# Attention stage: a raw buffer for each head weight, the first batch kept in SBUF, ctx split by column halves, and two of four output additions taken from VectorE

### What is the reference?

```python
q_hk = (hidden_q @ Wq.T).reshape(Bv, Sv, H, K)            # hidden_q = layernorm(x)
q_big = jnp.einsum('bshk,hkq->bshq', q_hk, w_kc_q)
q_big = _apply_rope(q_big, sin_q[None, :, None, :], cos_q[None, :, None, :])
kv_r = _apply_rope(kv_c, sin_k[None], cos_k[None])
q_r = jnp.einsum('bshq,hqr->bhsr', q_big, W_qr)
k_r = jnp.einsum('bld,hdr->bhlr', kv_r, W_kr)
attn = jax.nn.softmax(jnp.einsum('bhsr,bhlr->bhsl', q_r, k_r), axis=-1)
ctx_c = jnp.einsum('bhsl,bld->bhsd', attn, kv_r)
ctx_lat = jnp.einsum('bhsd,hkd->bhsk', ctx_c, w_kc_kv)
return ctx_lat.transpose(0, 2, 1, 3).reshape(Bv, Sv, H * K) @ Wo.T
```

### What does the change do?

Each head weight has a raw buffer of its own, and wq, wc and w1 of the next head are asked for together in the turn of batch 0, w2 in that of batch 1. ScalarE's high parts stand at other places in its order, and the low part of w2 goes to VectorE. The preparation works through the batches in the order 1, 2, 3, 0, so that batch 0's xs stays in SBUF, and it cuts wq and wc of head 0; some of its tables move into buffers that are filled later. ctx is copied out and cut in two halves of 256 columns. Of the four output tiles, the first two are scaled out of PSUM by ScalarE and added by GpSimd; VectorE keeps the other two, and their PSUM banks are dealt anew. The store of the top-k result and its tanh share one buffer.

```diff
-        xs = sb("xs1", [P, 2, 2, KT, SEQ], F32R)
+        ORDER = (1, 2, 3, 0)
+        other = sb("xs_other", [P, 2, KT, SEQ], F32R)
+        xs = (other, head0["xs"])
...
+            for b in ORDER:
...
+            sp.wait_ge(s_idx0h, 1)
+            sp.dma_start(head0["raw_q"], a["wq"][0]).then_inc(s_small, 16)
+            sp.dma_start(head0["raw_c"], a["wc"][0]).then_inc(s_small, 16)
...
-                sp.dma_start(a["xs"][n], xs[:, n % 2, :, :, :].rearrange("p c k t -> p (c k t)").bitcast(F32))\
+                sp.dma_start(a["xs"][ORDER[n]], xs[n % 2][:, :, :, :].rearrange("p c k t -> p (c k t)").bitcast(F32))\
...
+            pool.wait_ge(s_once, 4)
+            for w, raw in (("wq", "raw_q"), ("wc", "raw_c")):
+                pool.tensor_tensor(head0[w][:, 1, :], head0[raw], head0[w][:, 0, :], ALU.subtract)
...
+                if n == 0:
+                    act.wait_ge(s_rope, 6)
+                    weights(BATCH - 1)
+                    act.wait_ge(s_small, 144)
+                    for w, raw in (("wq", "raw_q"), ("wc", "raw_c")):
+                        act.activation(head0[w][:, 0, :], head0[raw], ACT.Copy).then_inc(s_once, 1)
...
-        xs = sb("xs", [P, 2, KT, SEQ], F32R)
-        raw = {m: sb("raw_" + m, [P, DIM]) for m in "ab"}
-        wq = sb("wq", [P, 2, KT * HK], F32R)
-        wc = sb("wc", [P, 2, 4 * P], F32R)
+        xs, wq, wc = (head0[m] for m in ("xs", "wq", "wc"))
+        raw = {"q": head0["raw_q"], "c": head0["raw_c"], "1": sb("raw_1", [P, D_CQ]), "2": sb("raw_2", [P, DIM])}
...
-        out_bank = (ps_t[2], ps_t[0], ps_t[1], ps_q)
+        out_bank = (*ps_t, ps_q)
...
-            load(raw["b"][:, :], a["wq"], 0, "b_in")
-            tokens(0, 0)
-            load(raw["a"][:, :], a["wc"], 0, "a_in")
+            load(raw["1"][:, :], a["w1"], 0, "w_in")
             sp.dma_start(rot[:, :, :], a["rot"]).then_inc(s["rot_in"], 16)
             replicate(0, 0)
-            sp.wait_ge(s["b_lo"], 1)
-            load(raw["b"][:, 0:D_CQ], a["w1"], 0, "b_in")
+            tokens(1, 1)
+            load(raw["2"][:, :], a["w2"], 0, "w2_in")
             load(aff[:, :], a["aff"], 0, "aff_in")
             replicate(0, 1)
-            tokens(1, 1)
...
-                    if b == 0:
-                        sp.wait_ge(s["a_lo"], h * 2 + 1)
+                    if b == 0 and more:
...
-                        load(raw["a"][:, :], a["w2"], h, "a_in")
-                        if more:
-                            need(sp, s["idx_cast"], h)
-                            stand(sp)
...
-                    if b == 1 and more:
-                        sp.wait_ge(s["b_lo"], h * 2 + 2)
-                        stand(sp)
-                        load(raw["b"][:, :], a["wq"], h + 1, "b_in")
-                    if b == 2 and more:
-                        sp.wait_ge(s["a_lo"], h * 2 + 2)
-                        stand(sp)
-                        load(raw["a"][:, :], a["wc"], h + 1, "a_in")
+                        load(idx[:, :], a["idx"], h + 1, "idx_in")
...
-                    if b == 3 and more:
-                        sp.wait_ge(s["b_lo"], h * 2 + 3)
+                        tokens(u + 2, (b + 2) % BATCH)
+                    if b == 0 and more:
+                        sp.wait_ge(s["w_lo"], h * 3 + 1)
                         stand(sp)
-                        load(raw["b"][:, 0:D_CQ], a["w1"], h + 1, "b_in")
-                    if b < 2 or more:
-                        tokens(u + 2, (b + 2) % BATCH)
+                        load(raw["q"][:, :], a["wq"], h + 1, "w_in")
+                        load(raw["c"][:, :], a["wc"], h + 1, "w_in")
+                        load(raw["1"][:, :], a["w1"], h + 1, "w_in")
+                    if b == 1 and more:
+                        sp.wait_ge(s["w2_lo"], h + 1)
+                        stand(sp)
+                        load(raw["2"][:, :], a["w2"], h + 1, "w2_in")
...
             def ctx_low(u):
-                pool.wait_ge(s["ctx_evac"], u * 2 + 2)
-                pool.tensor_tensor(ctx[:, 1, :], ctx_raw[:, :], ctx[:, 0, :], ALU.subtract).then_inc(s["ctx_lo"], 1)
-
-            low_part(wq, "b", 1)
-            low_part(wc, "a", 1)
+                for n in range(2):
+                    pool.wait_ge(s["ctx_evac"], u * 4 + 2 * n + 2)
+                    q = slice(n * 2 * P, (n + 1) * 2 * P)
+                    pool.tensor_tensor(ctx[:, 1, q], ctx_raw[:, q], ctx[:, 0, q], ALU.subtract).then_inc(s["ctx_lo"], 1)
+
+            def put_out(u, b):
+
+                for j in range(2):
+                    pool.wait_ge(s["o_copy"], u * 2 + j + 1)
+                    need(pool, s["o_put"], u * 2 - 6)
+                    xt = x_sb[:, b * SEQ_T + j, :]
+                    pool.tensor_tensor(xt, prod[:, 4 + j, :], xt, ALU.add).then_inc(s["o_put"], 1)
+
             ab_add(0)
             c_add(0)
-            low_part(w1, "b", 2)
...
-                    if b == 1:
-                        low_part(w2, "a", h * 2 + 2)
                     for t in range(QT):
                         query_low(u, t)
                     if not first:
                         ctx_low(u - 1)
                     if b == 3 and more:
-                        low_part(wq, "b", h * 2 + 3)
-                        low_part(wc, "a", h * 2 + 3)
-                        low_part(w1, "b", h * 2 + 4)
+                        low_part(wq, "q", h * 4 + 3)
+                        low_part(wc, "c", h * 4 + 4)
+                    if not first:
+                        put_out(u - 1, (b - 1) % 4)
...
-                act.activation(ctx_raw[:, :], ps_t[1][:, :], ACT.Copy).then_inc(s["ctx_evac"], 1)
-                act.activation(ctx[:, 0, :], ps_t[1][:, :], ACT.Copy).then_inc(s["ctx_evac"], 1)
+                for n in range(2):
+                    q = slice(n * 2 * P, (n + 1) * 2 * P)
+                    act.activation(ctx_raw[:, q], ps_t[1][:, q], ACT.Copy).then_inc(s["ctx_evac"], 1)
+                    act.activation(ctx[:, 0, q], ps_t[1][:, q], ACT.Copy).then_inc(s["ctx_evac"], 1)
+
+            def copy_out(u, b):
+
+                act.wait_ge(s["recip"], u + 1)
+                for j in range(2):
+                    act.wait_ge(s["o_full"], u * 4 + j + 1)
+                    need(act, s["o_put"], u * 2)
+                    act.activation(prod[:, 4 + j, :], out_bank[j][:, :], ACT.Copy, scale=rsum[:, b % 2, j:j + 1])\
+                        .then_inc(s["o_copy"], 1)
...
-            high_part(wq, "b", 1, "q_full", 0)
-            high_part(wc, "a", 1, "cc_full", 0)
-            high_part(w1, "b", 2, "qp_full", 0)
             evac_q(0)
+            high_part(w1, "1", "w", 16, "qp_full", 0)
...
-                    if b == 1:
-                        high_part(w2, "a", h * 2 + 2, "o_full", h * 16)
-                    if b == 3 and more:
-                        high_part(wq, "b", h * 2 + 3, "q_full", h * 4 + 4)
-                        high_part(wc, "a", h * 2 + 3, "cc_full", h * 8 + 8)
                     query_high(u, 0)
                     if not first:
                         evac_back(u - 1)
                     query_high(u, 1)
                     evac_lut(u)
                     query_high(u, 2)
+                    if b == 1:
+                        high_part(w2, "2", "w2", h * 16 + 16, "o_full", h * 16)
+                    if b == 3 and more:
+                        high_part(wq, "q", "w", h * 48 + 64, "q_full", h * 4 + 4)
+                        high_part(wc, "c", "w", h * 48 + 64, "cc_full", h * 8 + 8)
                     if not first:
                         evac_ctx(u - 1)
                     evac_qp(u)
-                    if b == 3 and more:
-                        high_part(w1, "b", h * 2 + 4, "qp_full", h * 4 + 4)
+                    if not first:
+                        copy_out(u - 1, (b - 1) % 4)
                     exps(u, b, (0, 1))
...
+                        need(act, s["aff_out"], h * 16)
+                        act.activation(kept[:, :], aff[:, :], ACT.Tanh, scale=0.5 * AFF_SCALE)\
...
+                    if b == 3 and more:
+                        high_part(w1, "1", "w", h * 48 + 64, "qp_full", h * 4 + 4)
...
-                if j < 3:
-
-                    need(pe, s["o_add"], u * 4 - 4 + (2, 3, 1)[j])
+                if j < 2:
+
+                    need(pe, s["o_copy"], u * 2 - 1 + j)
+                elif j == 2:
+                    need(pe, s["o_add"], u * 2 - 1)
...
                 if j == 0:
                     if b == 0:
-                        pe.wait_ge(s["a_lo"], h * 2 + 2)
-                    pe.wait_ge(s["ctx_lo"], u + 1)
+                        pe.wait_ge(s["w2_lo"], h + 1)
+                    pe.wait_ge(s["ctx_lo"], u * 2 + 1)
+                if j == 1:
+                    pe.wait_ge(s["ctx_evac"], u * 4 + 4)
+                if j == 2:
+                    pe.wait_ge(s["ctx_lo"], u * 2 + 2)
                 if j == 3:
-                    need(pe, s["o_add"], u * 4)
```

(188 more changed lines are left out.)

### Where does the old version spend its time?

The page is one execution under the profiler, slowest core; times in us unless marked ns, Lnnn a source line. Parts: engine busy times, 40 slices in busy tenths (PEclk is TensorE's granted clock), DMA queues, the critical chain, the costliest instruction groups (busy, mean ns, idle before and its releaser), DMA issues. The chain is left out here.

```text
span 2801.1 us, 48035 instructions
## 1 busy us (share of the span) xinstructions
PE 2467.6 (88%) x14872; PEld 1934.6 (69%) x14872; DVE 2061.3 (74%) x3444; ACT 1262.8 (45%) x2315; POOL 1412.3 (50%) x1225
## 2 busy tenths in 40 slices
PE   3658998889888988898889879999983999999997
PEld 1336666666666666666666658878773999999997
DVE  3348877888778878887878763666656888888885
ACT  2324444444444444444444433333322666666664
POOL 0034555455545554545455534434332777777774
PEclk7879999999999999999999989999996999999999
DMA  8686666677666667766766622001014999999996
GB/s 249 251 221 171 158 174 169 171 161 171 170 170 160 170 168 172 176 155 167 171 177 169 158 69 106 16 31 45 0 46 167 266 269 268 267 265 269 268 269 123
DMA packets 189337, 477.74 MB, mean 171 GB/s; under 512 B 46800, under 2 KB 66640, under 8 KB 180048
## 3 DMA queue, kind: packets, MB, share of 16 engines
q1 hardware_dynamic: 118496, 385.44, 50.5%
q0 software_dynamic: 28672, 67.13, 10.9%
q10 hardware_dynamic: 42096, 24.25, 3.0%
HBM read 396.63 MB, written 80.08 MB: 170 GB/s over the span
## 5 line engine op out<-in xcount | busy, mean ns | idle before, releaser
L556 POOL TENSOR_TENSOR qrot<-prod 128x512 f32<-128x512 f32 x128 | 162.3, 1291 | 505.9 <-DVE prod L906 505.9
L650 ACT ACTIVATE attn<-ps_s,nmax 128x512 f32<-128x512 f32 x256 | 175.2, 687 | 345.5 <-DVE nmax L922 345.5
L1652 POOL DMA_INDIRECT out<-y_e,rows x128 | 226.3, 1768 | 96.9 <-DMA out<-y_e,rows 43.2
L595 POOL TENSOR_TENSOR qcut<-qrot,qcut 128x512 fp32r<-128x512 f32 x192 | 255.5, 1360 | 0.0
L838 PE MATMUL ps_t<-attnT,kv 128*128 128x512 f32 x512 | 239.1, 610 | 0.7 <-ACT attnT L659 0.7
L952 DVE MAX8 top<-left 128x8 f32<-128x512 f32 x304 | 210.2, 691 | 19.8
L765 PE MATMUL ps_q<-xs,wq 128*128 128x512 f32 x768 | 189.2, 396 | 24.8 <-DMA xs<-via_xs 24.8
L954 DVE MATCH_REPLACE8 left<-top,left 128x512 f32<-128x512 f32 x288 | 194.8, 676 | 0.0
L765 PEld LDWEIGHTS ps_q<-xs,wq 128*128 128x128 f32 x768 | 147.2, 192 | 56.9 <-issue 24.3
L799 PE MATMUL ps_q<-qcut,w 128*128 128x512 f32 x576 | 174.8, 443 | 13.1 <-POOL qcut L595 11.7
L922 DVE TENSOR_REDUCE nmax<-ps_s 128x1 f32<-128x512 f32 x256 | 173.5, 686 | 14.5 <-PE ps_s L123 9.2
(11 more groups left out here) (240 smaller groups left out, 7441.6 us busy)
## 6 DMA issues: line engine op xcount, KB each, us to landing
xs<-via_xs SPq DMA_DIRECT2D x256, 512.0 KB, 6.3
idxr<-via_idxh SPq DMA_DIRECT2D x512, 132.0 KB, 5.3
raw_g<-in_w_gate SPq DMA_DIRECT2D x64, 512.0 KB, 6.1
raw_u<-in_w_up SPq DMA_DIRECT2D x64, 512.0 KB, 7.9
raw_d<-in_w_down SPq DMA_DIRECT2D x64, 512.0 KB, 5.7
idx<-in_idx SPq DMA_DIRECT2D x16, 528.0 KB, 7.9
via_xs<-xs SPq DMA_DIRECT2D x4, 2048.0 KB, 6.4
via_lutgu<-w_gu ACTq DMA_DIRECT2D x16, 352.0 KB, 3.1
```

What stands on the lines that cost most here:

```text
L556: pool.tensor_tensor(qrot[:, t, :], prod[:, 2 * t, :], prod[:, 2 * t + 1, :], ALU.add)\
L595: pool.tensor_tensor(qcut[:, 1, t, :], qrot[:, t, :], qcut[:, 0, t, :], ALU.subtract)\
L650: act.activation(attn[:, j, :], ps_s[j % 2][:, :], ACT.Exp, bias=nmax[:, b % 2, j:j + 1], accum_out=esum[:, b % 2, j:j + 1]).then_inc(s["e ...
L1652: pool.indirect_dma_start(a["acc"][:, :], bass.IndirectOffsetOnAxis(ap=rows[:, qq, n:n + 1], axis=0), y[:, qq % 2, n, :], None, compute_op ...
```

### How fast was the old version?

| what | before |
|---|---|
| time, median of 3 | 2804.39 us (2799.49 to 2809.17) |
| time of the profiled execution | 2802.86 us |
| its span | 2801.1 us |
| TensorE busy, whole span | 2467.6 us (88%) |
| VectorE busy | 2061.3 us (74%) |
| ScalarE busy | 1262.8 us (45%) |
| GpSimd busy | 1412.3 us (50%) |
| TensorE busy from 300 to 1300 us (attention) | 898.50 us of 1000 |
| VectorE, ScalarE, GpSimd busy there | 808.64, 446.02, 514.39 us |
| granted TensorE clock there | 0.97 |

### Faster or slower?

| what | before | after |
|---|---|---|
| time, median | 2803.27 us (2799.49 to 2809.17) | 2755.78 us (2754.48 to 2760.19) |
| TensorE busy, 300 to 1300 us | 898.50 us | 911.62 us |
| granted TensorE clock there | 0.97 | 0.96 |
| VectorE, ScalarE, GpSimd busy there | 808.64, 446.02, 514.39 us | 773.17, 516.90, 632.79 us |

The account below looks back on a forecast made before the run. TensorE was taken to set the pace in attention, with its idle time as the possible gain. Terms of 74 + 20 + 25 + 17 = 136 us led to a forecast of 2668 us, range 2635 to 2712.

Parts of the forecast that it names:

- TensorE sets the pace and its idle time is what can be won: Attention stage: TensorE is busy for most of each head, and the change can win only its idle time.
- The scores' wait behind the high part of w1: Once per head, scores wait for ScalarE's exponentials, held by w1's late load: 74 us, plus about 20 us of slow matmuls.
- the wait for ctx: TensorE's wait for GpSimd's low part of ctx: halves deliver first columns earlier, 0.4 us in 64 units, 25 us.
- The start: Start of attention: with batch 0 and its weights kept, the first projection and its copy start at once, 17 us.
- Moving two additions per unit from VectorE to ScalarE and GpSimd: Output additions: two VectorE passes per unit go; two ScalarE copies and two GpSimd adds have room; no separate gain counted.
- The strongest way to a slower end: ScalarE's two copies ahead of the exponentials: 2.4 us in 64 units costs 154 us, ending near 2820 us; slower 0.04.

### Why was the prediction wrong?

The forecast was 2668 us (2635 to 2712), from a sum of 136 us; measured were 2755.78 us, 47.5 us less than before. Faster was right, the amount was not: the gain is 1.7%, and a change under 2% is counted as none, to which the forecast gave a chance of 0.02.

The main cause: taking two additions per unit off VectorE, with the rest of the change, left 313 recorded instructions ahead of its loop over the heads where there had been 321, and at that place in VectorE's instruction stream each turn fetches its instructions again. VectorE's sequencer fell silent for 6.5 us after the loop's branch and again ahead of the first top-k maximum, 8.3 us of idle time per head; the query's low part came late, and TensorE waited for it, 77.4 us in 12 heads. With 16 idle instructions (waits on a semaphore that has long been reached) put ahead of the loop and nothing else changed, the kernel took 2651.26 us, 104.5 us less, inside the forecast's range.

- **TensorE sets the pace and its idle time is what can be won: right.** With the loop moved by these 16 instructions, TensorE was busy for 975.74 us of 1000 from 300 to 1300 us, against 898.50 us in the kernel before.
- **The scores' wait behind the high part of w1 goes, 94 us with its slow matmuls, and the wait for ctx, 25 us: right, and a little low.** TensorE's waits for the exponentials (59.3 us) and for ctx (27.5 us) were both absent after the change from its waits between 300 and 1400 us. With the loop moved, a turn of the loop, which is one head, fell from 92.74 to 83.98 us, 114 us in 13 turns, where the forecast's terms come to 102 us for 13 heads. No run separates the two terms.
- **The start gives 17 us: right in size.** The first scores matmul began at 165.40 us in place of 182.88 us, 17.5 us earlier; with the loop moved it began at 169.60 us, 13.3 us earlier. The end of the stores remained, as was said, with 14.14 us ahead of the first projection. What remained behind it was not the load of the rope table, as forecast, but that of the lookup's indices, for which VectorE stood 8.21 us and TensorE behind it 9.53 us.
- **Moving two additions per unit from VectorE to ScalarE and GpSimd only takes work away from VectorE: this step failed.** Room on the other two engines there was. But the sum treated fewer VectorE instructions as free, and had no term for where the instructions stand. The missing term is 13 x (92.05 - 83.98) = 105 us. Most of its 8.07 us per head is the wait for the query's low part (77.4 us in 12 heads, against 3.9 us in 13 with the loop moved); the matmuls that follow it at 0.63 in place of 0.39 us are in the rest. The whole change without it gives 2804.56 - 2651.26 = 153 us, against the 136 us forecast.
- **The strongest way to a slower end was sought in the wrong place.** It was that ScalarE's two copies of output tiles would hold the exponentials up by 2.4 us in every unit. With the loop moved, the copies were there all the same, and TensorE's listed waits for ScalarE came to 5.9 us in 13 turns, none of them for the exponentials.

The kernel before had no such cost because its loop stood well: with 120 idle instructions ahead of the loop, which by the estimate of 128 instructions to a packet (below) put it where it stands in the changed kernel, it took 2858.52 us in place of 2804.56 us, with 53 instruction packets from 450 to 1450 us where it has none.

### What carries over to other kernels?

After a change to a kernel with loops, look at the instruction packets and at the records of the loop's branch in each engine, even where the change only removes work: instruction packets that come in every turn, and idle time put down to "issue" right behind a branch, meant here that the loop was fetched again. A few instructions more or fewer ahead of the loop may cure it (here 16 did and 2 did not), and an experiment of that kind separates it at once from a wait for data. When a gain is missing, ask first whether the old wait is gone from its row and which wait took its place at the same rhythm.

### What did the runs show of the hardware?

VectorE records 271 instructions per turn of the loop in the changed kernel and 285 in the one before, and the shorter loop is the one that was fetched anew, so length alone does not decide. In all five kernels (before, before with 120 idle instructions ahead of the loop, changed, changed with 2 and with 16) the rhythm was all or nothing: five packets of about 8 KB per turn in queue q14, or none. Where packets come, VectorE is silent twice, after the branch and again a few instructions on. The second silence fell behind the fourth instruction of the loop in the changed kernel, and behind the second once two were added, so a packet ends there; and 120 more instructions in the kernel before, which has 8 more ahead of the loop, put it behind the fourth again, as if a packet held 128 instructions. By that estimate the loop touches four packets where it is slow (4 + 128 + 128 + 11 in the changed kernel) and three where it is not. How many packets an engine keeps, no run here measured.

The silence after the branch was 6.5 us in the changed kernel and 3.5 us in the one before with the 120 instructions (1037.2 to 1040.7 us). Why they differ stays open, as two things differ between them and neither was tried alone. In the changed kernel two instruction packets fell into that silence, with the DMA engines moving 314 GB/s, in the other kernel one packet, at 117 GB/s. Other transfers do not explain the second silence: the DMA engines moved 7 GB/s from 1067.0 to 1070.1 us in the changed kernel, and nothing but one instruction packet from 1040.7 to 1043.2 us in the other, and VectorE was silent for 2.8 and 2.2 us all the same.

The Trainium skill, page "Runtime: NRT & Kernel Launch", section "Instruction fetch mechanics", says that an engine's instruction memory is a first-in, first-out store that the sequencer refills by its own DMA queue, and that a taken branch to a target outside the blocks held forces a fetch before execution goes on. The traces agree: 6.5 us from VectorE's branch to its next instruction where packets come, 0.3 us where none do. That page of the Trainium skill gives 16 KiB to a block. Queue q8 moved packets of that size here (0.67 MB in 41), but those of q14, which come and go with VectorE's silence, were about 8 KB, and in the kernel before with the 120 instructions a single one of them lies between the branch and the next instruction; for VectorE's loop the measurement decides.
